# Moving the modulation rows behind the dt projections and the split of B and C

**Profiler page.** How to read it: one execution, slowest core, us unless ns; L and a number is a source line. 1 busy time by engine, 2 the same in 40 slices (tenths; PEclk the granted TensorE clock), 3 DMA queues, 4 the chain that set the end, 5 groups by cost and what they waited for, 6 DMA issues and landing times.

```text
span 517.3 us, 5634 instructions; the slowest of 8 cores (510.2 to 517.3 us)
## 1 busy us (share of the span) xinstructions
PE 372.2 (72%) x1896; PEld 240.8 (47%) x1896; DVE 398.2 (77%) x537; ACT 244.5 (47%) x395; POOL 230.4 (45%) x176
## 2 busy tenths in 40 slices
PE   0959473446476567277497969886785879999995
PEld 0735252334355326256243724545453648475673
DVE  2347999999999999999999997999778253223335
ACT  1435831463575278432628556462330482817342
POOL 2005353662647545448469355384527334203023
PEclk9978686668976779599759987998898899999999
DMA  6872202202211200020000000000000001000001
GB/s 167 236 147 40 85 0 81 81 3 80 64 58 42 81 1 0 1 82 0 0 1 0 2 1 0 1 1 0 1 1 1 0 2 42 0 2 1 0 1 41
DMA packets 22904, 17.46 MB, mean 34 GB/s; under 512 B 9686, under 2 KB 20060, under 8 KB 22876
## 3 DMA queue, kind: packets, MB, share of 16 engines
q1 hardware_dynamic: 20700, 15.01, 10.8%
q10 hardware_dynamic: 2176, 2.10, 1.5%
HBM read 16.05 MB, written 1.05 MB: 33 GB/s over the span
## 4 chain that ended last, share of the span: by engine, by line
PE 23%; DVE 22%; issue 10%; ACT 2%; POOL 0%; DVEq 0%; ACTq 0%; POOLq 0%
PE hp L754 9%; PE ep L773 7%; DVE ring L1472 6%; PE ep L777 3%; DVE u L1458 2%; DVE st_b L1115 1%; ACT hid L1025 1%; DVE ring L1484 1%; DVE hid L1348 1%; PE misc L677 1%; DVE dtx L1324 1%; DVE na L1365 1%; DVE y L1336 1%; PE misc L731 1%; PE bcp L798 1%
## 5 line engine op out<-in xcount | busy, mean ns | idle before, releaser
L561 POOL TENSOR_TENSOR y<-y,ring 128x1024 f32<-128x1024 f32 x29 | 73.0, 2516 | 102.6 <-DVE ring L1484 102.6
L497 POOL TENSOR_TENSOR hid<-full,hid 128x512 f16<-128x512 f32 x40 | 53.3, 1342 | 81.1 <-ACT hid L1025 81.0
L1024 ACT ACTIVATE full<-hp,b 128x512 f32<-128x512 f32 x64 | 44.0, 688 | 91.7 <-PE hp L754 77.9
L653 PE MATMUL bcp<-bcs,sel 128*128 128x512 bf16 x64 | 28.0, 454 | 44.7 <-DVE u L1458 27.1
L1472 DVE TENSOR_TENSOR_SCAN ring<-ring,state,u 128x512 f32<-128x512 f32 x32 | 58.1, 1819 | 0.0
L773 PE MATMUL ep<-weh,hid 128*128 128x256 f16 x192 | 47.2, 284 | 11.4 <-DVE na L1365 11.4
L1472 DVE TENSOR_TENSOR_SCAN ring<-ring,u 128x512 f32<-128x512 f32 x32 | 50.5, 1618 | 0.0
L1348 DVE TENSOR_TENSOR hid<-full,hid 128x512 f16<-128x512 f32 x24 | 21.1, 879 | 36.0 <-ACT hid L1025 36.0
L773 PE MATMUL ep<-wel,hid 128*128 128x256 f16 x192 | 47.2, 283 | 0.0
L1365 DVE SCALAR_TENSOR_TENSOR na<-ep,wE,na 128x256 f32<-128x256 f32 x48 | 22.5, 478 | 31.4 <-PE ep L777 31.4
L754 PE MATMUL hp<-xnh,w1h 128*128 128x512 f16 x128 | 41.4, 408 | 5.8 <-ACT hid L1025 5.2
(11 more groups left out here) (255 smaller groups left out, 817.5 us busy)
## 6 DMA issues: line engine op xcount, KB each, us to landing
xr<-in_L_ffn_ew_dram SPq DMA_DIRECT2D x12, 512.0 KB, 3.6
xr<-in_L_ffn_aw_dram SPq DMA_DIRECT2D x4, 512.0 KB, 7.2
xin<-in_L_attn_x_dram SPq DMA_DIRECT2D x2, 512.0 KB, 5.2
ring<-in_L_wmod_dram SPq DMA_DIRECT2D x1, 1024.0 KB, 11.5
xr<-in_L_attn_x_dram SPq DMA_DIRECT2D x2, 512.0 KB, 4.2
out_dram<-ring SPq DMA_DIRECT2D x8, 128.0 KB, 1.7
hid<-in_L_ffn_gens_dram ACTq DMA_DIRECT2D x2, 256.0 KB, 5.3
hid<-in_gens_t_dram ACTq DMA_DIRECT2D x2, 256.0 KB, 7.1
```

The costliest lines, as they stand in the source:

```text
L497: G.tensor_tensor(hidl[:, h // ME % 2, h % ME, :], full[:, h % FULL, :], hidh[:, h // ME % 2, h % ME, :], ALU.subtract).then_inc(s_hlo_p, 1)
L561: G.tensor_tensor(y[:], y[:], ring[:, PLACE[sc][n], :, :], ALU.add).then_inc(s_y, 1)
L653: M(bcp[i % 3][:], sel[:, j * NS + n:j * NS + n + 1].to_broadcast([P, P]), bcs[:, c, :], start=True, stop=True).then_inc(s_bb, 1)
L1024: A(full[:, h % FULL, :], hp[h % 2][:], ACT.Gelu, bias=b1[:, h:h + 1], scale=1.0 / WS)
```

**Timings so far.**

- time, median of 3 runs: 520.52 us (520.0 to 523.82)
- profiled execution, slowest core: span 517.3 us
- spans of the 8 cores: 510.2 to 517.3 us
- granted TensorE clock, die 0 / die 1: 0.860 / 0.858
- PE busy: 372.2 us (72%)
- DVE busy: 398.2 us (77%)
- ACT busy: 244.5 us (47%)
- POOL busy: 230.4 us (45%)

**Computes.**

```python
mod = (_silu(L0_c) @ L0_wmod).reshape(L0_c.shape[0], 6, 1, -1)
sa, ca, ga, sb, cb, gb = (mod[:, 0], mod[:, 1], mod[:, 2], mod[:, 3], mod[:, 4], mod[:, 5])
ga = (2 * (ga >= 0) - 1) * jnp.maximum(jnp.abs(ga), 0.25)
gb = (2 * (gb >= 0) - 1) * jnp.maximum(jnp.abs(gb), 0.25)
h = _layernorm(x, axis=-1) * (1 + ca) + sa
x = x + ga * mamba(h)
h = _layernorm(x, axis=-1) * (1 + cb) + sb
x = x + gb * ffn(h)

# in mamba: x_conv is the convolved, silu-gated projection
BC = x_conv @ W_bc + b_bc
dt = jax.nn.softplus(x_conv @ W_dt + b_dt)
def step(h, inp):                       # 16 states, 1024 steps
    xt, dtt, Bt, Ct = inp
    dA = jnp.exp(dtt[:, :, None] * A)
    h = h * dA + (dtt * xt)[:, :, None] * Bt[:, None, :]
    y = jnp.einsum('bdn,bn->bd', h, Ct) + xt * D
    return (h, y)
```

**Modification.** TensorE does the row matmuls at the end of slot -5, behind the second dt projection and ahead of that slot's unit of the matrix exponential, instead of in slot -8. VectorE does its part in slot -4, behind the split of B and C and ahead of the exponential's updates, instead of in slot -7. GpSimd does its part in slot -3 instead of -7; it had nothing in between. No instruction is added or removed.

```diff
@@ gpsimd
             for slot in range(SLOT0, SLOT1):
                 n, f, sc, b, m, q = at(slot)
-                if slot == -7:
+                if slot == -3:
                     mod_rows()
@@ tensor
             def fill(slot):
-                if slot == -8:
+                if slot == -5:
                     mod_rows()
                 for rd, i in units_at(slot):
                     exp_unit(rd, i)
@@ vector, setup(slot)
-                if slot == -7:
+                if slot == -4:
                     mod_rows()
                 for rd, i in units_taken_at(slot):
```

**After the run.** Slower: a run takes 0.79% more time than it did.

The changed kernel takes 525.19 us, the median of 12 runs, against 521.39 us for the kernel before in 12 runs beside it: a ratio of 1.0079, 95% interval 1.0051 to 1.0107, or 4.1 us slower.

| | before | after |
|---|---|---|
| span, slowest core | 517.3 us | 522.5 us |
| spans of the 8 cores | 510.2 to 517.3 us | 513.4 to 522.5 us |
| PE / DVE busy | 372.2 / 398.2 us | 376.1 / 398.9 us |
| ACT / POOL busy | 244.5 / 230.4 us | 244.5 / 228.7 us |

A forecast was written before the change was run, and what follows sets the result against it. The prediction took VectorE's serial work in the front, before the scans, to bound the kernel. Its terms, +1.0 idle, -2.8 blocking relieved and +4 blocking added, were summed to about +2 us, or 522.0 us, range 518.0 to 526.0.

The forecast's parts named there:

- +1.0: Front, before the first gate product: VectorE starts at 43.2 instead of 42.21 us, so its idle time grows by 1.0 us.
- -2.8: Ahead of the split: GpSimd's row and y products no longer hold back a gate product and the softplus sums, 2.8 us.
- +4: Behind the split: GpSimd's same work blocks the exponential's updates, dt times x and first scans, estimated 3 to 5 us.
- What bounds the kernel: VectorE's serial front before the scans counts, not TensorE's or ScalarE's gains; VectorE is busy nine tenths from about 65 us.
- The start: First gate column waits for the FFN parameters, landing at 43.2 us; VectorE starts then instead of 42.21, 1.0 us more idle.
- The blocking: GpSimd's collisions with VectorE: 2.8 us relieved at gate product and softplus, 3 to 5 us new behind the split.
- The other side: Parameters land near 40 us, collisions hit single operations: VectorE starts 2 us earlier, 517.5 us; faster by over 1%: 0.10.

**Why the prediction was right in direction and too small.**

The prediction was 522.0 us, in a range of 518 to 526. Its terms (+1.0, -2.8, +4) add up to +2.2, which on 520.5 us is 522.7 and not 522.0. The measured 525.19 lies near the upper end of the range.

**The main cause: most of VectorE's row work was free where it stood, and it is paid in full where it went.** Before, VectorE did the 2.7 us of copies and clamps largely while it had to wait for the last FFN parameter in any case: on four cores it was done when that load landed, on two up to 0.5 us later, on the other two 1.6 to 1.8 us later. Now it idles there (5 to 10 us on every core, ended by that load) and does the rows behind the split, in the serial work that ends with the first scans. With only GpSimd's part moved and VectorE's rows left in their old place, the stretch from the first gate product (L1204) to the last product of state 0 (L1484) took 24.70 us, against 27.41 in the changed kernel and 23.06 in the one before: 2.71 us of the 4.35 that this stretch grew are the moved row work. Less the 0.5 us by which the stretch now starts earlier, the row work costs 2.2 us. The other 1.6 us are GpSimd's products (three for the rows, and y behind them), which held VectorE up for 2.7 us where they stood and hold it up for 4.3 where they went. The changed kernel takes 525.19 us against 521.39 (ratio 1.0079), and with GpSimd's part alone moved it was 522.39 (ratio 1.002, which is not clear of noise; the split into 2.2 and 1.6 us rests on the profiled stretch).

**What bounds the kernel: right.** The prediction said that only VectorE's serial front counts, and not that the dt projections start earlier. The front grew by 3.85 us on the average core, and the time from there to the end stayed (448.66 and 448.57 us; in the three experiments' executions it was 449.7 to 450.9, so a change of under some 2 us there would not show). Putting TensorE's matmuls back alone left the time at 525.31 us. Two details of this step were off. VectorE's busy share between 65 and 360 us is not nine tenths throughout: the slice at 310 us shows seven. And the first spread of B does wait for VectorE's copies, but that costs nothing: on core 5 it was done at 54.12 us, 6.6 us before the product that uses it.

**The start: mis-sized, the step that failed.** The prediction had the first gate product move from 44.94 to 43.2 us, a gain of 1.7 that pays for most of the 2.7 us added later (it put this as 1.0 us more idle time). That was read from one core, whose row matmuls waited long for the modulation load. Over the eight cores the gate product moved from 41.84 to 41.35 us, a gain of 0.5, because on six of them it already started within 0.4 us of the parameters' landing. From one execution to another that start moves as much by itself (with GpSimd's part alone moved, where nothing ahead of it had changed, it was 40.78 us), but the lag behind the landing shows the same gain: 0.52 us before, 0.09 after. On the average core the idle time ahead of VectorE's next work ends 2.8 us later (38.54 to 41.35), not 1.0. With that the sum is -0.5 (start) + 2.7 (row work) - 2.7 (blocking relieved) + 4.3 (blocking added) = 3.8 us, where the prediction had about 2; 1.2 of the 1.6 us between them are the start.

**The blocking: right, in size too.** Forecast: 2.8 us relieved ahead of the split and 3 to 5 us new behind it. Measured: 2.7 relieved (gate columns 1.84, softplus 0.84) and 4.3 new (3.43 between the split and the first u, 0.85 in the first scans). With GpSimd's three row products cut to one column each, 3.3 us of it went and the kernel took 521.03 us (ratio 1.0007). The net is 1.6 us of the loss. That the cut gives back nearly all of the loss doesn't make blocking the whole cause: it takes away a cost that the three products had in the kernel before too, in their old place.

In the changed kernel an operation of eight columns took 1.25 us instead of 0.19 and ended 0.05 us after GpSimd's product did. The Trainium skill, in "SBUF — State Buffer", section "SBUF: two separate sides", calls the port pair that VectorE and GpSimd share an exclusive lock, for a VectorE operation with two SBUF inputs against a GpSimd operation that reads SBUF: whoever starts first holds it for the whole instruction and the other one blocks. The trace agrees for GpSimd's two-input products. It doesn't for a GpSimd operation with one input, and the measurement decides: in the kernel before, a two-input operation of VectorE that began inside one of 0.85 us took 0.49 us, against 0.43 alone.

**The other side: it didn't come.** The prediction's way to a faster kernel was that the parameters land near 40 us on the slowest core and the collisions hit single operations only. On the slowest core they landed near 43 us. They did land near 40 us or earlier on other cores (gate products from 38.9 us), but there too the stretch behind them took the same 27.4 us.

**What to carry to other kernels.**

Before work is moved off an engine's path, look at what that engine waits for next in its list: if it is a load that lands no earlier, the work was free as far as it ended before the landing, and behind it it is paid in full. Read such a wait on all cores, since the slowest core's page shows one landing time of many (37.7 to 43.7 us here). In this kernel GpSimd's two-input operations cost least where VectorE waited (in the kernel before, the stretch took 21.68 us on core 4, where VectorE waited 2 us behind its rows, and 23.27 on four others) and nothing beside a reduction with one SBUF input; beside VectorE's two-input operations they held it up, and that shows as longer durations (1.76 us for 0.68) and not as idle time.

**What the runs showed of the hardware.**

VectorE's blocking by GpSimd was sharp and regular. In the changed kernel and in the one with GpSimd's part alone moved, the operations behind the split took the same 1.76, 1.78 and 1.25 us one after the other: each ended behind one product of GpSimd, and one operation of VectorE went by for each product. In the kernel each of the three products waits for the one before it, so VectorE's operation had begun before the next product could. The time between the first gate product and the last product of state 0 was then the same on all cores of an execution to within 0.1 us (27.37 to 27.44), while in the kernel before, where the two lists met at other moments from core to core, it ran from 21.68 to 23.77.

Which operations are held is seen in the kernel before, on core 5: a reduction, with one input in SBUF, ran at its 1.22 us beside a product of GpSimd, and a product of VectorE that took 0.43 us alone took 0.49 inside a one-input operation of GpSimd.

```profile
45.10 2.19 POOL L468 TENSOR_TENSOR y<-y 128x512 f32<-128x512 f32 x1 [34.51 <-DVE y L1150]
...
46.19 1.22 DVE L1207 TENSOR_REDUCE aw_col<-u 128x4 f32<-128x1024 f32 x1
...
51.90 0.85 POOL L473 TENSOR_SCALAR rows<-res 128x256 f32<-128x256 f32 x1
...
52.08 0.49 DVE L1210 TENSOR_TENSOR u<-ab_bc,sg 128x256 f32<-128x256 f32 x1
```

The row matmuls ran faster behind other matmuls: 3.60 us for the eight passes after the dt projection, against 5.88 us after 6.1 us of idle time. The granted TensorE clock was 1.00 of full speed from 38.5 to 42.2 us in the changed kernel and 0.62 on average from 36.2 to 42.2 us in the kernel before (core 5 in both), so there part of them ran at the lower of the clock's two levels. In the changed kernel VectorE doesn't wait for these matmuls. In the kernel before it did, and where they took longest (5.88 and 6.58 us, cores 5 and 7) its row work ended latest behind the load, by 1.8 and 1.6 us.
